# The 32 rounds of a gated delta-rule layer: unrolled code turned into a hardware loop of six rounds

## The chip, the cores and the metric

The kernel runs on one core of one Trainium2 chip. The core has five engines that run side by side, each with an instruction stream of its own: PE (matrix products), DVE (vector work), ACT (activations, copies out of PSUM), POOL (general work on SBUF) and SP (it issues the DMAs here). They meet only in semaphores: an instruction waits until a semaphore has reached a value, and raises another when it is done. The metric is the device time of one execution in microseconds (us), as the median of several.

## The reference

The input `x` is 4 sequences of 512 tokens of width 256. It is layer-normed, sent through a gated delta-rule attention `s` with 16 key/query heads and 32 value heads of width 128, and through a small gated feed-forward block whose weights come from a table of 16 numbers; the result is `x + s * silu(ffn)`. What fills the time is the attention:

```python
q, k, v, z = heads of xn @ W_qkvz.T          # per head of 128
q, k, v = silu(causal_conv_of_4_taps([q, k, v]))
beta, g = sigmoid(b), -exp(A_log) * softplus(a + dt_bias)
q, k = rmsnorm(q) / sqrt(128), rmsnorm(k) / sqrt(128)
# in chunks of 64 tokens, g summed up inside each chunk
decay = tril(exp(g_i - g_j))
M = stril(einsum(k_beta, k) * decay)
T = inverse(eye + M)                         # 64 x 64, lower triangular
v_c, k_cumdecay = T @ v_beta, T @ (k_beta * exp(g))
for each of the chunks in order:             # the state runs through them
    attn = (q_i @ k_i.T) * dec_i
    v_new = v_i - kcd_i @ state
    out_i = (q_i * exp(g_i)) @ state + attn @ v_new
    state = state * exp(g_last) + (k_i * exp(g_last - g_i)).T @ v_new
h = rmsnorm(out) * norm_w * silu(z)
s = h @ W_out.T
```

## The kernel before

A round is one key/query head `h` with its two value heads, for two of the four sequences (`par` 0 or 1). There are 16 x 2 = 32 rounds, and the order of the work on every engine is written out by hand: each engine's block defines helpers and a `body(R)`, and hands it to `rounds(eng, body)`. `R` is a `Round`: it turns the count of a semaphore inside one round into the count since the start, `self.it * per + (first + n)`, where `self.it = h * 2 + par`. Every `wait_ge` of the rounds has a target of this kind, through `R.at(...)` or through `R.use(...)` in the helpers `wait_open`, `wait_full` and `wait_read` (lines 209 to 227). In the kernel before, `h` and `par` are Python numbers, so each target is a constant in the instruction.

One round goes like this. `invert` (PE lines 439 to 445, ACT 785 and 807, DVE 1004, 1014, 1015) doubles the inverted blocks in five levels: PE makes the products `P1 = W U` (L439, L440), ACT copies them to SBUF (L785), PE makes the second products (L443, L445), DVE merges them into X (L1015) and transposes X (L1004); `Xs` is ACT's copy of half of X for the next second products. Beside this PE runs the projections of the following round (L407), ACT and DVE their convolution (L705 and L919) and SiLU. `zproj` (L427) and `keys_through` (L529) come next. `recur` walks the eight chunks: PE corrects the values with the state (L565), reads the output part (L573), DVE scales the new values (`Vn`, L1034), PE multiplies them by the keys (L591), DVE adds that to the decayed state (`St`, L1053; the decayed state `Sd` is POOL's, L1157). Last come `begin` of the following round (L457 to L470, DVE L980, L981, L989), the gating of the output (DVE L1074) and the output projection (PE L625, DVE L1083). Before the rounds stands the layer norm with the gates, behind them the feed-forward block.

Bank numbers are PSUM banks: semaphore `full4` says that PE has filled bank 4, `read4` that its reader is done with it. An instruction can carry one wait. Where it needs more, the others stand in semaphore instructions ahead of it on its queue; such a one can raise a semaphore too, as `dve.wait_ge(...)` and `dve.sem_inc(done, 1)` do together. The profile names them by the engine with a q: `DVEq L1077`.

Of the kernel before, what the change touches and what calls it, by code (L numbers as in the profile page):

```python
# [17 lines left out]
HQK, RATIO, HD, TAPS = 16, 2, 128, 4  # L18
# [12 lines left out]
NEG = -3.0e38  # L31
LEVELS = 6
WIDE = S // (BB * NC)

# [87 lines left out]
def build(nc, x, consts, resets_in, wqkvz, wba, convw, dtb, alog, normw, wout, lut, idx, out):  # L124
# [3 lines left out]
    with ExitStack() as ctx:  # L128
# [98 lines left out]

        def rounds(eng, body):

            for h in range(HQK):  # L230
                for par in range(2):
                    last = h == HQK - 1
                    body(Round(h, par, nxt=not last or par == 0, h_goes_on=not last))

        HEAD = Round(0, 0, head=True)

# [23 lines left out]
        def _(sp):  # L260
# [56 lines left out]
            def body(R):  # L317
# [26 lines left out]
                if R.par == 1 and R.nxt:  # L344
                    wait_full(sp, R, "z", 3)
                    load_wz(R.h + 1)

            rounds(sp, body)
            last = Round(HQK - 1, 1, nxt=False)
            wait_read(sp, last, "vt", 3)  # L350
# [12 lines left out]
        def _(pe):  # L363
# [48 lines left out]
            def lengths(R, i):  # L412
# [3 lines left out]
                for b in range(BB):  # L416
                    for c in range(NC):
                        n, odd = (b * NC + c) // 2, c % 2
                        m = pe.matmul(bank[odd * C:(odd + 1) * C, n * WIDE:(n + 1) * WIDE],  # L419
                                      sqk[:, i * BB + b, c * C:(c + 1) * C], ones[:, 0:WIDE], start=True, stop=True)  # L420
                m.then_inc(filled, 1)
# [223 lines left out]
            def body(R):  # L645
# [7 lines left out]
                outputs(R)  # L653

            rounds(pe, body)

# [20 lines left out]
        def _(act):  # L678
# [152 lines left out]

            begin(Round(0, 0))
            rounds(act, body)
            for g in range(B):
                for f in range(len(AHEAD) if g == 0 else 0, FT):
# [10 lines left out]
        def _(dve):  # L846
# [79 lines left out]
            def sums(bank, dst, scale, more):  # L926

                for odd in range(2):
                    src = bank[odd * C:(odd + 1) * C, 0:BB * NC // 2 * WIDE].rearrange("p (b c w) -> p b c w", b=BB, w=WIDE)
                    for a in range(RATIO):  # L930
# [372 lines left out]
```

## Time and profile before

| | |
|---|---|
| median of 3 runs | 2588.56 us (2588.13 to 2591.05) |
| the profiled execution | 2588.13 us, its span 2586.3 us |
| busy, share of the span | PE 94%, PEld 73%, POOL 70%, DVE 65%, ACT 58% |
| start of the first and of the last round (the small ACT instruction that opens a round) | 92.2 and 2378.6 us |
| one round, (2378.6 - 92.2) / 31 | 73.75 us |

The span runs from the first to the last instruction. PEld is the loading of weights into PE's array. Busy time counts only the engines' own work: instructions that set registers, branch or handle semaphores are not in it, so what they cost shows only as idle time of the engine behind them. The chain of waits is followed back from the last instruction, at each step to what released it; in it "issue" is time in which an engine waited for nothing that the profile shows.

### The profile page before, as it was taken

Reading aid. Unit: us, or ns where it says so; the run is one execution under the profiler, and the core shown is the slowest. Engines: PE = TensorE matmul, PEld = TensorE weight load, DVE = VectorE, ACT = ScalarE, POOL = GpSimd, SP = SyncE. Lnnn points to the kernel's source line nnn. Section 1 sums busy time; section 2 is a strip of 40 time slices with the busy share of each in tenths; the row PEclk is TensorE's granted clock in tenths of the full one; section 3 lists DMA queues with packets and bytes.
Section 4 is the critical chain, followed back from the end, with each engine's and each line's share of the span. In section 5 each row is a group of like instructions: output and inputs, shape, how many; then the busy total and the mean of one; then the engine's idle time right before and its main releaser. Section 6 shows DMA issues by size and latency. Waiting matters only on the chain.

```text
span 2586.3 us, 102174 instructions
## 1 busy us (share of the span) xinstructions
PE 2430.3 (94%) x44496; PEld 1880.6 (73%) x44496; DVE 1670.5 (65%) x2955; ACT 1493.0 (58%) x3237; POOL 1809.1 (70%) x1837
## 2 busy tenths in 40 slices
PE   4899999999999999999999999999999999999899
PEld 3677777777777777777777777777777777777544
DVE  6676666667766766667666666676667666765422
ACT  2765565665656656656556566665565666655211
POOL 2787777778877777788777777787777777877300
PEclk8899999999999999999999999999999999999999
DMA  3111111111111101111111101111111111111100
GB/s 112 42 29 35 38 33 25 26 42 29 37 35 37 38 17 34 33 42 29 35 38 34 26 25 42 30 37 35 38 38 20 31 33 42 29 36 27 37 27 17
DMA packets 71051, 89.94 MB, mean 35 GB/s; under 512 B 16720, under 2 KB 39376, under 8 KB 70480
## 3 DMA queue, kind: packets, MB, share of 16 engines
q1 hardware_dynamic: 70608, 83.40, 12.7%
q8 instruction: 355, 5.82, 1.0%
q14 instruction: 88, 0.72, 0.1%
HBM read 78.30 MB, written 5.08 MB: 32 GB/s over the span
## 4 chain that ended last, share of the span: by engine, by line
PE 62%; DVE 31%; issue 4%; ACT 1%; DMA 1%; DVEq 1%; POOL 0%; POOLq 0%; SPq 0%; ACTq 0%
PE ps_two L427 9%; DVE cacc L919 9%; PE ps_two L625 9%; DVE XW L1004 6%; PE ps_p L565 5%; DVE XW L1015 4%; PE ps_p L443 3%; PE ps_state L591 3%; PE ps_two L615 3%; PE ps_p L439 3%; PE ps_two L419 3%; DVE hT L1074 2%; PE ps_p L457 2%; DVE Vn L1034 2%; PE ps_p L573 2%
## 5 line engine op out<-in xcount | busy, mean ns | idle before, releaser
L1157 POOL TENSOR_TENSOR Sd<-St,el 128x512 f32<-128x512 f32 x192 | 201.3, 1048 | 508.7 <-ACT eg L731 410.5
L1195 POOL TENSOR_SCALAR hT<-idx_s,lutb 128x134 f32<-128x134 int32 x480 | 355.4, 743 | 27.1
L1034 DVE TENSOR_SCALAR Vn<-ps_p,bR 128x128 f32<-128x128 f32 x512 | 165.4, 349 | 265.8 <-PE ps_p L538 179.3
L807 ACT ACTIVATE Xs<-XW 64x512 f32<-64x512 f32 x320 | 201.1, 628 | 186.2 <-DVE XW L1015 177.6
L919 DVE SCALAR_TENSOR_TENSOR cacc<-ps_two,cw,cacc 128x1022 f32<-128x1022 f32 (+2 forms) x192 | 243.1, 1266 | 41.8 <-ACT cacc L705 31.4
L919 DVE SCALAR_TENSOR_TENSOR cacc<-ps_state,cw,cacc 128x1022 f32<-128x1022 f32 (+2 forms) x192 | 244.4, 1273 | 38.0 <-ACT cacc L705 24.1
L407 PE MATMUL ps_state<-xnT,w_qkv 128*128 128x256 f32 x1024 | 256.9, 394 | 5.9 <-DVEq L924 5.9
L407 PE MATMUL ps_two<-xnT,w_qkv 128*128 128x256 f32 x1024 | 255.0, 392 | 0.0
L439 PEld LDWEIGHTS ps_p<-XW,U 64*64 64x64 f32 x5120 | 170.1, 136 | 112.0 <-issue 111.7
L427 PE MATMUL ps_two<-xnT,w_z 128*128 128x512 f32 x512 | 244.9, 611 | 0.8
L439 PE MATMUL ps_p<-XW,U 64*64 64x64 f32 x5120 | 189.5, 222 | 52.4 <-DVE XW L1004 49.5
L625 PE MATMUL ps_two<-w_o,hT 128*128 128x256 f32 x1024 | 226.3, 379 | 0.0
L1004 DVE STREAM_TRANSPOSE XW<-XW 128x1024 f32<-128x1024 f32 x160 | 199.2, 1245 | 36.5 <-DVE XW L1015 31.5
L785 ACT ACTIVATE P<-ps_p 128x1024 f32<-128x1024 f32 x160 | 163.7, 1023 | 98.8 <-PE ps_p L440 98.5
L443 PEld LDWEIGHTS ps_p<-XW,P 64*64 64x64 f32 x5120 | 163.0, 134 | 69.1 <-issue 69.1
L407 PEld LDWEIGHTS ps_state<-xnT,w_qkv 128*128 128x128 f32 x1024 | 185.7, 191 | 37.1 <-DVEq L924 6.3
L826 ACT ACTIVATE P<-ps_p 128x128 f32<-128x128 f32 x256 | 67.4, 278 | 249.6 <-PE ps_p L543 249.6
L625 PEld LDWEIGHTS ps_two<-w_o,hT 128*128 128x128 f32 x1024 | 192.1, 190 | 24.8
L407 PEld LDWEIGHTS ps_two<-xnT,w_qkv 128*128 128x128 f32 x1024 | 184.6, 190 | 29.6
L565 PE MATMUL ps_p<-St,Kg 128*64 128x128 f32 x1792 | 161.4, 292 | 34.1 <-DVE St L1053 30.5
L1168 POOL TENSOR_TENSOR qg<-qg,kq 128x512 f32<-128x512 f32 x128 | 190.6, 1521 | 0.0
L440 PE MATMUL ps_p<-XW,U 64*64 64x64 f32 x5120 | 189.2, 222 | 0.2
(165 smaller groups left out, 6248.4 us busy)
## 6 DMA issues: line engine op xcount, KB each, us to landing
qg<-g_scratch SPq DMA_DIRECT2D x64, 512.0 KB, 7.5
g_st<-g_scratch SPq DMA_DIRECT2D x64, 256.0 KB, 5.8
w_qkv<-in_wqkvz SPq DMA_DIRECT2D x16, 512.0 KB, 3.8
w_z<-in_wqkvz SPq DMA_DIRECT2D x16, 256.0 KB, 3.1
w_o<-in_wout SPq DMA_DIRECT2D x16, 256.0 KB, 2.7
idx_s<-in_idx SPq DMA_DIRECT2D x32, 67.0 KB, 1.8
fw_scratch<-looked_up SPq DMA_DIRECT2D x32, 67.0 KB, 1.7
Kg<-in_x SPq DMA_DIRECT2D x2, 1024.0 KB, 6.1
```

The source lines that it names most:

```text
L407: m = pe.matmul(bank[:, t0:t0 + S // 2], w_qkv[:, k, kind * P:(kind + 1) * P], rows, start=(k == 0), stop=(k == KD - 1))
L427: m = pe.matmul(bank[:, :], w_z[:, k, a * P:(a + 1) * P], xnT[:, k, cols(R.par, b)], start=(k == 0), stop=(k == KD - 1))
L439: left = pe.matmul(banks[0][0][same, cols], U[same, 0, c, :], W[same, 0, c, :], start=True, stop=True)
L443: left = pe.matmul(banks[0][0][same, cols], P1[same, 0, c, :], X[same, 0, c, :], start=True, stop=True)
L565: m = pe.matmul(olds[b][0][r, 0:P], Kg[:, b, c, r], St[:, cur, b, a, :], start=False, stop=True, skip_group_check=True)
L625: m = pe.matmul(bank[:, b * D:(b + 1) * D], hT[:, t, b, 1 - a, :], w_o[:, a, :], start=(a == 0), stop=(a == RATIO - 1))
L807: act.activation(Xs[(1 - a) * C:(2 - a) * C], X[a * C:(a + 1) * C, 1], ACT.Copy).then_inc(s["x_c"], 1)
L919: dve.scalar_tensor_tensor(dst, both[n][:, :, 0:S - t], cw[:, kind, 3 - t:4 - t], dst, ALU.mult, ALU.add).then_inc(s["taps"], 1)
L1004: dve.transpose(flat(W), flat(X)).then_inc(xs, 1)
L1034: dve.tensor_scalar(Vn[:, cur, b], bank[:, 0:P], bR[:, R.par, b, c:c + 1], None, ALU.mult).then_inc(done, 1)
L1157: pool.tensor_tensor(Sd[:, :, :, :], St[:, c % 2, :, :, :], el[:, R.par, :, :, c].unsqueeze(3).broadcast_to([P, BB, RATIO, P]), ALU.mult). ...
L1195: m = pool.tensor_scalar(slots[k], idx_s[:, :], float(k), lutb[:, k:k + 1], ALU.is_equal, ALU.mult)
```

## The change

`rounds` no longer calls the body 32 times with numbers. It opens a hardware loop on the engine, with a counter `g` in a register that runs from 0 to 4, and the loop's body holds three heads, so six rounds; the 16th head's two rounds stand behind the loop, with constants.

```diff
@@ -31,6 +31,7 @@
 NEG = -3.0e38
 LEVELS = 6
 WIDE = S // (BB * NC)
+GROUP = 3
@@ -227,10 +228,12 @@
         def rounds(eng, body):
 
-            for h in range(HQK):
-                for par in range(2):
-                    last = h == HQK - 1
-                    body(Round(h, par, nxt=not last or par == 0, h_goes_on=not last))
+            with eng.Fori(0, (HQK - 1) // GROUP) as g:
+                for u in range(GROUP):
+                    for par in range(2):
+                        body(Round(g * GROUP + u, par))
+            for par in range(2):
+                body(Round(HQK - 1, par, nxt=(par == 0), h_goes_on=False))
```

The engines' own instructions and their order stay. Since `h` is now `g * 3 + u`, every target in the loop is a register's value, and instructions that compute it stand in the stream: `REGISTER_ALU` is one such computation, `ISA` several in one instruction. They can carry a wait themselves, and then take the place of a semaphore instruction. The loop body of six rounds has 607 REGISTER_ALU and 86 ISA on PE, 454 and 84 on DVE, 265 and 84 on ACT, 159 and 77 on POOL, 1 and 70 on SP; semaphore instructions are 234 on PE where six rounds had some 375, and 221 on DVE where they had some 327. Each engine ends an iteration with a compare-and-branch to the loop's head. Since lines are added, L1053 of before is L1056 after, and so on (3 more behind the changed place).

The rows below show three places word for word, each engine's stream with the semaphores that a row waits for. The rows of before fold the semaphore instructions into the row behind them.

DVE in `recur`, chunks 1 and 2 of a round (`kn` and `rk` are key lengths, `full6` is PE's new part of the state, `sd_c` POOL's decayed state). Before:

```order
L932 TENSOR_SCALAR kn<-ps_two 64x8 [waits full1]
L932 TENSOR_SCALAR kn<-ps_two 64x8 x3
L1053 TENSOR_TENSOR St<-Sd,ps_state 128x256 [waits n2_c,sd_c,full6]
L1053 TENSOR_TENSOR St<-Sd,ps_state 128x256
L1034 TENSOR_SCALAR Vn<-ps_p,bR 128x128 [waits st_c,full4]
L1034 TENSOR_SCALAR Vn<-ps_p,bR 128x128 [waits full5]
L946 RECIPROCAL rk<-kn 128x16 [waits n2_c]
L949 TENSOR_TENSOR bR<-rk,sc 128x16 [waits ld_round,n2_c]
L1053 TENSOR_TENSOR St<-Sd,ps_state 128x256 [waits sd_c,full6]
```

The same stretch after, from the key lengths' last rows to the addition of chunk 2:

```order
L942 ISA
L221 REGISTER_ALU [waits n2_c]
L1050 ISA [waits full6]
L1056 TENSOR_TENSOR St<-Sd,ps_state 128x256 [waits sd_c]
L1056 TENSOR_TENSOR St<-Sd,ps_state 128x256
...
L952 TENSOR_TENSOR bR<-rk,sc 128x16 [waits ld_round]
L221 REGISTER_ALU
L1050 REGISTER_ALU [waits full6]
L1056 TENSOR_TENSOR St<-Sd,ps_state 128x256 [waits sd_c]
L1056 TENSOR_TENSOR St<-Sd,ps_state 128x256
```

The wait for `full6`, which the addition itself carried, now stands on a register instruction ahead of it, and the addition carries the wait for `sd_c`. In chunk 1 one instruction more stands between the key lengths and the addition.

PE at the second products of a level (`read2` and `read3`: ACT has copied the first products; `x_c`: ACT's `Xs` is there; `read4`, `read5`: the banks are free). Before:

```order
L407 MATMUL ps_state<-xnT,w_qkv 128x256 [waits read6]
L407 MATMUL ps_state<-xnT,w_qkv 128x256 x2
L443 MATMUL ps_p<-XW,P 64x64 [waits read4,read5,x_c,read2,read3]
L445 MATMUL ps_p<-Xs,P 64x64
```

After:

```order
L215 REGISTER_ALU
L410 MATMUL ps_two<-xnT,w_qkv 128x256 [waits read0]
L410 MATMUL ps_two<-xnT,w_qkv 128x256 x2
L227 REGISTER_ALU
L227 REGISTER_ALU [waits read2]
L485 REGISTER_ALU [waits read3]
L215 REGISTER_ALU [waits x_c]
L215 REGISTER_ALU [waits read4]
L446 MATMUL ps_p<-XW,P 64x64 [waits read5]
```

Before, three semaphore instructions held these waits, and the last of the three was the one for `read2` and `read3`. Now two register instructions and one semaphore instruction follow the wait for `read3`.

DVE in `begin`, between the two halves of U and X (`normed_o`: the gating of the old round's output is written). After:

```order
L1077 SCALAR_TENSOR_TENSOR hT<-ps_two,gpar,z 128x512 [waits full1]
L221 ISA [waits normed_o]
L983 SCALAR_TENSOR_TENSOR U<-ps_state,DB 128x256 [waits full6]
L984 SCALAR_TENSOR_TENSOR XW<-ps_state,DB 128x256
L221 ISA
L983 SCALAR_TENSOR_TENSOR U<-ps_state,DB 128x256 [waits full7]
```

Before, one semaphore instruction stood at the first ISA's place and nothing at the second's. That semaphore instruction is still there, folded into the ISA's row: the ISA stands behind it.

## Rows read from the trace of the kernel before

**Rows 1.** The page's busy times, and engines of the chain of waits.

```profile
PE 2430.3 (94%) x44496; PEld 1880.6 (73%) x44496; DVE 1670.5 (65%) x2955; ACT 1493.0 (58%) x3237; POOL 1809.1 (70%) x1837
...
PE 62%; DVE 31%; issue 4%; ACT 1%; DMA 1%; DVEq 1%; POOL 0%; POOLq 0%; SPq 0%; ACTq 0%
```

**Rows 2.** Chain of waits, levels 1, 2 and 5 of a round: start, us, what.

```profile
1202.47 0.20 PE ps_p L443
...
1209.35 0.20 PE ps_p L443
...
1210.44 0.08 PE ps_p L445
1210.56 0.08 issue
...
1212.83 1.17 DVE cacc L919
...
1214.23 1.29 DVE cacc L919
...
1228.84 0.20 PE ps_p L443
```

**Rows 3.** Chain of waits, chunks 2 and 4, `begin` and the output projection.

```profile
1244.71 0.64 PE ps_state L591 x16
...
1245.38 0.43 DVE St L1053
...
1250.38 0.03 issue
1250.40 0.02 DVEq L1077
1250.42 0.09 issue
1250.51 0.02 DVEq L1047
1250.54 0.04 issue
...
1262.15 0.03 issue
1262.18 0.02 DVEq L1077
1262.20 0.09 issue
1262.29 0.26 DVE U L980
...
1266.76 6.91 PE ps_two L625 x32
```

**Rows 4.** ACT in order of time, levels 1, 2 and 5.

```profile
1201.13 1.02 ACT L785 ACTIVATE P<-ps_p 128x1024 f32<-128x1024 f32 x1 [1.88 <-PE ps_p L440]
...
1208.00 1.02 ACT L785 ACTIVATE P<-ps_p 128x1024 f32<-128x1024 f32 x1 [0.48 <-PE ps_p L440]
...
1227.11 1.02 ACT L785 ACTIVATE P<-ps_p 128x1024 f32<-128x1024 f32 x1
```

**Rows 5.** Waits over the whole span: us in total, times, longest.

```profile
POOL Sd L1157 <- ACT eg L731: 410.5, 31, 13.9
...
DVE St L1053 <- POOL Sd L1157: 10.2, 32, 0.6
```

**Rows 6.** DMA: the larger instruction queue; a small transfer's us from issue to landing.

```profile
q8 instruction: 355, 5.82, 1.0%
...
sc<-sc_scratch SPq DMA_DIRECT2D x64, 8.0 KB, 1.7
```

**Rows 7.** DVE and ACT in order of time, around a round's first work.

```profile
1203.76 0.06 DVE L1014 MEMSET carry<- 128x1 f32 x1 [3.15 <-PE ps_p L445]
...
1274.91 1.02 ACT L785 ACTIVATE P<-ps_p 128x1024 f32<-128x1024 f32 x1 [1.88 <-PE ps_p L440]
```

## The prediction

> **What bounds the kernel now.** I read the page's busy line and the engines of the chain first, then the chain inside one round, then ACT's order of time where the chain runs close past it, and last the waits and the DMA queues. The first gives the picture: PE is busy 94% of the span, yet only 62% of the chain is PE and 31% is DVE [rows 1]. So a round is a relay. PE works for DVE, DVE for PE, and PE's projections only fill the time between. No engine's total decides; the handovers do. The chain inside a round shows what a handover costs. Where a DVE instruction carries the wait itself, it starts 0.03 us after the PE work that it waited for (1244.71 + 0.64 = 1245.35, then 1245.38). Where one semaphore instruction stands between (DVEq L1077 ahead of U), the gap is 0.03 + 0.02 + 0.09 = 0.14 us. Where two stand there (L1077, then L1047), it is 0.03 + 0.02 + 0.09 + 0.02 + 0.04 = 0.20 us, with the roundings 0.20 to 0.21 [rows 3]. These small pieces are the only thing that this change touches, and 30 of the 32 rounds are in the loop.
>
> **What stays.** Each engine does the same work in the same order; both programs have two rounds with constants at the end. Matmul count, DMA bytes and buffers are as before, so the sum has only three kinds of terms: register instructions, waits that changed their holder, and the loop's four jumps back.
>
> **The price of a register instruction.** The trace of before has none on these engines. The nearest row is the second semaphore instruction: 0.21 - 0.14 = 0.07 us. Its own visible length, 0.02 us, is the low end, and the whole step from one to the next, 0.02 + 0.09 = 0.11 us, the high one [rows 3]. Below nothing it can't go by itself. I take 0.07 us, since it is what an additional one costs in the same place, and 0.10 us for an ISA that computes several values, between 0.07 and the 0.11 of a whole step.
>
> **Where it is hidden.** PE gets (607 + 86) / 6 = 115 register instructions a round, DVE 90, ACT 58, POOL 39. Most stand behind an instruction that is long under way: DVE's register for the second tap stands behind a tap of 1.29 us [rows 2], the one for the wait on `xs` behind the merge. The sequencer executes them meanwhile, and none of these costs anything as long as the work behind which they stand is longer than they are. POOL stands idle for up to 13.9 us a round ahead of its first decayed state (410.5 us in 31 waits), so its 39 x 0.07 = 2.7 us are covered [rows 5]. What counts is a register instruction between a wait that the sequencer holds and the next work, on the chain.
>
> **Where it shows**, per round:
> - Levels 2 and 3, DVE. Between the third tap of one kind and the first of the next stand two semaphore instructions, and now a register instruction behind them. The gap is 1214.00 to 1214.23 now, and DVE works almost without pause there [rows 2]. 2 x 0.07 = 0.14 us (0.04 to 0.22). Level 4 has it too, but the chain leaves DVE for PE ahead of it.
> - Levels 1 and 2, PE at L443. ACT's copy ends at 1201.13 + 1.02 = 1202.15 and 1208.00 + 1.02 = 1209.02 [rows 4]; L443 starts at 1202.47 and 1209.35 [rows 2], 0.32 and 0.33 us later. Two steps of about 0.11 and a start of 0.03 need 0.25 of it (ACT's raising of `read3`, PE's wait), so 0.08 is free. Three instructions now follow the wait for `read3` where none did: 3 x 0.07 - 0.08 = 0.13, twice 0.26 us (0 to 0.50). In level 5 the copy ends at 1228.13 and L443 starts at 1228.84, 0.71 us later: hidden. In levels 3 and 4 DVE is the later one.
> - `recur`, DVE. In chunk 1 a register instruction and an ISA stand where one semaphore instruction stood: 0.07 + 0.03 = 0.10 us. In chunk 2 the addition loses its own wait for `full6`: the sequencer wakes, computes and hands the addition over, 0.14 us behind PE where it was 0.03 [rows 3], so 0.11 us, and one register more hides behind Vn. Behind the addition are PE's state products, which now come that much later, with the whole chain. In chunk 4 one more register instruction stands behind the gating: 0.07 us. In chunks 3, 5 and 6 the count on the chain is as before. Together 0.28 us (0.15 to 0.43).
> - `begin`, DVE: the ISA between `normed_o` and U, ahead of the `on` that releases PE: 0.10 us (0.02 to 0.15).
>
> The sum is 0.14 + 0.26 + 0.28 + 0.10 = 0.78 us a round, 30 x 0.78 = 23.4 us; the ends are 0.2 and 1.3 us, so 6 and 39 us.
>
> **The jumps back.** Five iterations have four. Code comes in over two queues: the first moved 5.82 MB in 355 packets, 16.4 KB each, in 1.0% of 16 engines' span, so 0.010 x 16 x 2586.3 / 355 = 1.17 us a packet; the small transfers of 8 KB land 1.7 us after their issue [rows 6]. If the code at the loop's head must be fetched, PE stands for about 1.7 + 1.2 = 2.9 us, less what is queued. Ahead of the jump PE still has the output projection, one run of 6.91 us [rows 3], of which a good part is in its queue when the sequencer reaches the jump. DVE is idle for 3.15 us ahead of a round's first merge and ACT for 1.88 us ahead of its first copy [rows 7]; their last work of a round carries its own waits, so their sequencers come early to the jump. I take 0.5 us each, 2 us, with ends of 0 and 4 x 2.9 = 12 us. The Trainium skill, Runtime: NRT & Kernel Launch, section Instruction fetch mechanics, says that a taken branch out of the small window of loaded code forces a fetch before the engine goes on; by that rule the four fetches are certain, and only the cover decides. Its page Advanced Engine Details and Errata, section Control Flow Timing, gives about 108 ns for a compare-and-branch, which would be 0.4 us for four; no row here shows one.
>
> **The forecast**: 2588.1 + 23.4 + 2 = 2613.5 us, against the profiled execution's own 2588.13 us, which lies 0.4 us under the median; so 2614 us, slower by 1.0%.
>
> **The rivals.**
> - All of it is hidden (2590 us). For it speaks that PE is 94% busy and that the queues run ahead; against it, that the chain shows the same small pieces at each handover with a semaphore instruction in front, so they aren't hidden today. It needs a register instruction at the low end, and slack at L443.
> - Faster: waits change to the better holder. In chunk 5 POOL's decayed state comes last (10.2 us in 32 waits [rows 5]); before, a semaphore instruction held this wait, now the addition does: 0.11 us less. At the merges of levels 1, 2 and 5 the wait for the bank that fills last is now the instruction's own, worth up to 0.06 us each, the 0.08 that the chain shows ahead of a merge, behind PE's L445 [rows 2], less some 0.02. That is 0.11 + 0.18 = 0.29 us a round, 30 x 0.29 = 8.7 us, so 2579 us if registers are free. It decides once the terms above stay under 0.12 us a round. The low ends already sum to 0.2, so this needs all of them to be wrong.
> - Much slower: cover fails. DVE has about 72 more instructions a round than before (90 less the 18 semaphore instructions that went), 72 x 0.07 = 5.0 us; if a quarter of them shows, that is 1.25 us a round on top of the 23.4: 30 x 1.25 = 37 us, 2613.5 + 37 = 2651 us. The jumps lead to a similar place by the rule of the Trainium skill named above. In rows: the round's first 3.8 us on PE use up more than one packet of code, and if three packets come one after the other with nothing loaded ahead, a jump costs 3 x 2.9 = 8.7 us, four cost 35 us, 2588 + 24 + 35 = 2647 us. For both speaks that nothing in the trace shows a jump; against them, the idle times of DVE, ACT and POOL at these places.
>
> **How the numbers follow.** The forecast's case (2594 to 2640 us) has 0.62, all hidden 0.13, faster 0.07, much slower 0.18. A measurement of this kernel can tell about 0.2%, 5 us, from no change: faster 0.07, same 0.14, slower 0.79. The range leaves out the faster rival and what lies beyond the much slower one with a few us more: 2587 to 2666 us.
>
> **What would show it.** In the profile after, the instruction counts of the engines stay, PE's share falls to 93%, and POOL's and DVE's busy us don't move. A round within an iteration lasts 73.8 + 0.8 = 74.6 us, all 30 alike, and the last two as before. The start of St in chunk 2 lies 0.14 us behind PE's L591 instead of 0.03; the gap between the taps is 0.30 instead of 0.23; L443 starts 0.45 us behind the end of ACT's copy. The four rounds behind a jump are at most 3 us longer than the others. The forecast is wrong if rounds are as long as before (then the register instructions are free), if a few of the gaps grow by 0.3 us or more (the price is wrong), or if the excess sits at the four jumps, behind the sixth, twelfth, eighteenth and twenty-fourth round.

## The result, and the profile after

The changed kernel takes 2644.51 us (median of 4 runs, 2644.47 to 2650.55); the kernel before takes 2588.84 us (2588.13 to 2591.05) beside it. The ratio is 1.0224, with a 95% interval from 1.0209 to 1.0239: slower by 56 us, where 25 were forecast. The direction was right and the time lies inside the stated range, but the change is more than twice the one forecast.

The page of the changed kernel: the busy line and the chain by engines. They answer to [rows 1].

```profile
PE 2454.5 (93%) x44496; PEld 1890.7 (72%) x44496; DVE 1660.8 (63%) x2955; ACT 1495.7 (57%) x3238; POOL 1810.3 (68%) x1837
...
PE 70%; DVE 20%; issue 6%; DMA 1%; ACT 1%; DVEq 1%; POOL 1%; SPq 0%; POOLq 0%; ACTq 0%
```

The counts of the engines' instructions are as before but for one, and the busy times are so within 1%. The one is on ACT: a load of an activation table (1.28 us), which the loop's head now holds ahead of the first round too. The first level of the first round lasts 10.15 us instead of 8.25, and 8.26 when PE alone loops. The chain has moved: DVE's share fell from 31% to 20%, PE's rose from 62% to 70%, and "issue" from 4% to 6%. So it is not more work that ends later. The relay now waits for PE at places where it used to wait for DVE.

Two figures of each round were worked out from the starts of PE's first products of a level (L439 before, L442 after): the four stretches from one level's first product to the next, and what remains from level 5 to the next round. Medians of rounds 9 to 30, in us:

| | levels 1 to 4 | level 5, recurrence, next begin | second products behind ACT's copy, levels 1 / 2 / 3 / 4 / 5 |
|---|---|---|---|
| before | 25.85 | 47.84 | 0.25 / 0.26 / 0.29 / 0.29 / 0.65 |
| after | 26.59 | 48.41 | 0.52 / 0.52 / 0.52 / 0.52 / 0.70 |

"Levels" and "the rest" below mean these two sums. A steady round is thus 0.74 + 0.57 = 1.31 us longer, over 30 rounds 39 us. The other 17 us are irregular. They lie mostly in the three rounds around each jump: 75.9, 77.4 and 76.2 us around the first one, against some 75.05 in a steady round.

The chain of waits of the changed kernel in a steady round, ahead of the second products (start, length, what):

```profile
857.59 1.49 PE ps_state L410 x6
859.08 0.16 issue
859.24 0.24 PE ps_p L446
```

L446 is L443 of before. In [rows 2] it followed PE's own work; now 0.16 us of "issue" stand in front of it, with nothing under way on PE. The sequencer's own records show what it does there: the last of ACT's signals is raised at 858.76 us, and from 858.77 us on five control instructions start 0.092 us apart before the first weights can be loaded, at 859.21 us. In the kernel before, one semaphore instruction stands there.

### The profile page after: what moved, and what is told of

The parts are those of the page before. It is cut to its first block, busy times and chain, and to the rows that moved or that the text cites. A ratio compares the mean times of both kernels' runs of the same rounds, so it can differ in the third digit from the quotient of the medians.

```text
span 2643.0 us, 110109 instructions
## 1 busy us (share of the span) xinstructions
PE 2454.5 (93%) x44496; PEld 1890.7 (72%) x44496; DVE 1660.8 (63%) x2955; ACT 1495.7 (57%) x3238; POOL 1810.3 (68%) x1837
## 4 chain that ended last, share of the span: by engine, by line
PE 70%; DVE 20%; issue 6%; DMA 1%; ACT 1%; DVEq 1%; POOL 1%; SPq 0%; POOLq 0%; ACTq 0%
PE ps_two L430 9%; PE ps_two L628 8%; DVE XW L1007 6%; PE ps_p L568 5%; PE ps_state L410 4%; PE ps_two L410 4%; DVE XW L1018 4%; PE ps_p L446 4%; PE ps_p L443 4%; PE ps_p L448 4%; PE ps_p L442 3%; PE ps_state L594 3%; PE ps_two L618 3%; DVE hT L1077 2%; PE ps_two L422 2%
## 5 line engine op out<-in xcount | busy, mean ns | idle before, releaser
L442 PEld LDWEIGHTS ps_p<-XW,U 64*64 64x64 f32 x5120 | 167.8, 135 | 112.3 <-issue 112.3
L446 PEld LDWEIGHTS ps_p<-XW,P 64*64 64x64 f32 x5120 | 169.4, 135 | 99.2 <-issue 98.5
L442 PE MATMUL ps_p<-XW,U 64*64 64x64 f32 x5120 | 186.5, 221 | 52.9 <-DVE XW L1007 37.8
L446 PE MATMUL ps_p<-XW,P 64*64 64x64 f32 x5120 | 189.8, 221 | 22.2 <-issue 12.1
L448 PE MATMUL ps_p<-Xs,P 64*64 64x64 f32 x5120 | 190.4, 222 | 0.9 <-issue 0.8
```

Of the source, the lines that this page charges most:

```text
L442: left = pe.matmul(banks[0][0][same, cols], U[same, 0, c, :], W[same, 0, c, :], start=True, stop=True)
L446: left = pe.matmul(banks[0][0][same, cols], P1[same, 0, c, :], X[same, 0, c, :], start=True, stop=True)
L448: right = pe.matmul(banks[1][0][same, cols], P1[other, 1, c, :], Xs[other, c, :], start=True, stop=True)
```

## Experiments

**Which engine's loop costs.** Two kernels, each with the loop on a part of the engines and the rest unrolled. (TensorE is PE, VectorE DVE, ScalarE ACT and SyncE SP.)

```diff
-            with eng.Fori(0, (HQK - 1) // GROUP) as g:
+            if eng is nc.tensor:        # the second kernel: is not
+                with eng.Fori(0, (HQK - 1) // GROUP) as g:
...
+            else:
+                for h in range(HQK - 1):
```

The loop on TensorE alone. 

> Only PE runs the hardware loop; DVE, ACT, POOL and SP are unrolled with constants as before. Theory A (the loss is PE's: its register instructions behind the wait for read3 in levels 1 to 4, 0.74 us a round, and its code that has to be fetched at the four jumps, some 4.2 us each): 2589 + 30 x 0.75 + 4 x 4.2 = 2628 us, with each of the four rounds behind a jump 2 to 3 us longer than the others. Rival B (the loss is spread evenly over the engines, most of it the register instructions of DVE and ACT): under 2610 us. Rival C (the jumps cost time because all five engines fetch at once): the rounds behind a jump are as long as their neighbours.

Measured: 2631.84 us (2627.61 to 2632.61), ratio 1.0159 (1.0142 to 1.0176), 4 us above theory A. The levels take 26.79 us, the rest 47.99.

The loop on the four others. 

> The complement: DVE, ACT, POOL and SP run the loop, PE is unrolled with constants. Theory A: what is left is recur, begin and the taps on DVE, about 0.57 us a round and nothing at the jumps: 2589 + 17 = 2606 us. Rival B: over 2625 us. Rival C: the rounds behind a jump stay longer here too, by 2 us or more.

Measured: 2597.91 us (2596.57 to 2599.66), ratio 1.0035 (1.0024 to 1.0047), 8 us under theory A. The levels take 25.74 us (0.11 less than before), the rest 48.20, and no round behind a jump stands out. The sixth round of each iteration does, by 0.35 us: DVE's first merge starts that much later, in all five iterations, also in the one without a jump behind it. It is 1.7 us in all, and its cause stays open. So 43 of the 56 us come from TensorE's loop, and 9 from all the others together. VectorE, to which the prediction gave two thirds of a round's sum (0.52 of 0.78), costs nothing in the levels. In the rest of the round the four engines cost 0.36 us, where the forecast for recurrence and begin was 0.38.

**The order of TensorE's waits.** In the loop kernel, the waits ahead of the second products are reordered, so that the wait for the readers of the first products, which ACT's copy ends, comes last:

```diff
+                    pe.wait_ge(s["x_c"], R.at(2 * lv, 0, 10))
+                    banks = [wait_open(pe, R, "p2", (lv, b)) for b in range(BB)]
                     for b in range(BB):
                         wait_read(pe, R, "p1", (lv, b))
-                    pe.wait_ge(s["x_c"], R.at(2 * lv, 0, 10))
-                    products([wait_open(pe, R, "p2", (lv, b)) for b in range(BB)], False)
+                    products(banks, False)
```

> The changed kernel, with PE's waits ahead of the second products asked for in another order: x_c, read4 and read5 first, read2 and read3, which come last, at the end. So only one instruction follows the wait that ends last. Theory A: the gap from the end of ACT's copy to L446 falls from 0.52 to under 0.33 us in levels 1 to 4, 0.19 to 0.22 us each, 30 x 0.8 = 24 us: 2620 us. Rival E (the mere number of register instructions counts, in whatever order): 2644 us, since it is the same number.

Measured: 2623.58 us (2621.66 to 2624.39), ratio 1.0133 (1.0116 to 1.015). No instruction was taken away, and 21 us went, close to the 24 of theory A. The second products stand 0.27 to 0.31 us behind ACT's copy again, and the levels take 25.74 us, as with PE unrolled. One row tells the same: the time in which PE's weight load waits for nothing that the profile shows, ahead of the second products (total, times, longest). The kernel before:

```profile
PEld ps_p L443 <- issue: 69.1, 160, 1.4
```

The changed kernel:

```profile
PEld ps_p L446 <- issue: 98.5, 165, 2.0
```

The changed kernel with the waits reordered:

```profile
PEld ps_p L446 <- issue: 74.6, 165, 1.6
```

29.4 us more by the change, 23.9 of them gone by the order.

**Control instructions put into the unrolled kernel.** The same price without any loop or register: the kernel before with three more semaphore increments in every level, once behind the waits of the second products and once ahead of them.

```diff
-                    products([wait_open(pe, R, "p2", (lv, b)) for b in range(BB)], False)
+                    banks = [wait_open(pe, R, "p2", (lv, b)) for b in range(BB)]
+                    for _ in range(3):
+                        pe.sem_inc(s["tiled"], 1)
+                    products(banks, False)
```

Behind. 

> The kernel before, unrolled, with three more semaphore increments of TensorE's sequencer in each of the levels 1 to 4, behind the last wait ahead of the second products: 12 in a round. In the trace of the loop on all engines, control instructions that stand behind an open wait start 0.092 us apart on TensorE. Theory A (what the loop costs in a steady round is control instructions behind a wait that ends last, of whatever kind): 4 levels x 3 x 0.092 = 1.1 us a round, over 32 rounds 35 us, so about 2624 us, and the L443 products start some 0.28 us later behind the ACT copy than the 0.25 to 0.29 us of before. Rival B (the price belongs to register waits alone, or the slack in front of these products hides it): 2589 us.

Measured: 2629.21 us (2627.91 to 2630.99), ratio 1.0155 (1.0138 to 1.0171), 40 us more. (There are 15 increments in a round, since level 5 has them as well; 12 are on the path of levels 1 to 4.) The second products start 0.59 us behind the copy, 0.34 later than in levels 1 and 2 of before: 0.11 us for each increment on average. (Their records start 0.15 us apart, and the first weight load stands closer behind the last of them than it stood behind the wait.) Theory A holds, 5 us above its figure. Its row:

```profile
PEld ps_p L443 <- issue: 109.1, 162, 1.9
```

That is 40.0 us above the 69.1 of before, as much as the kernel lost. The price hangs on the place, not on the kind: an instruction that only raises a semaphore costs at least as much as a register instruction.

Ahead. 

> The kernel before with the same three increments in each level, but ahead of the waits of the second products, where TensorE's sequencer waits anyway. Theory A (only what stands behind the last wait costs): no change, 2589 us within 2 us. Rival B (each instruction costs wherever it stands): as much as with the increments behind the waits, near 2624 us.

Measured: 2602.49 us (2597.56 to 2603.51), ratio 1.0054 (1.0038 to 1.0071). Neither theory holds. In rounds 10 to 19 the kernel is as fast as before (73.66 us), so the increments themselves are hidden, and in rounds 2 to 9 and 22 to 30 it is 0.3 to 1.7 us longer. There the second products, 0.94 us from first to last start elsewhere, take up to 1.77, with one pause inside. Added over all levels this excess is 12.9 us, nearly the 13.7 that were lost. It comes back after some 20 rounds. With 2829 recorded PE instructions a round, against 2814, the code moves on by 13 instructions a round counted modulo 256, and 256 / 13 is 19.7.

**The same rounds at another place of the code.** Nothing in a round is changed, and 90 increments stand once at the start of PE's program, where it waits for constants.

```diff
+            for _ in range(90):
+                pe.sem_inc(s["tiled"], 1)
             pe.wait_ge(s["ld_const"], 16 * n_const)
```

> The kernel before, with 90 increments once at the start of TensorE's program, where TensorE waits for the constants; its rounds hold what they held. In the run with the increments ahead of the waits the rounds were 1.2 us longer only where the program stood some 20 to 110 instructions further on, counted modulo 256: in rounds 1 to 8 and again in 22 to 30, with a stop of up to 0.8 us inside the second products, and none between. Theory F (TensorE's code comes in pieces of 16 KB, 256 instructions of 64 B, and a product phase of 256 instructions that begins at a bad place of a piece stops for the next one): the 90 increments put nearly all rounds at the bad place, since a round is 2814 recorded instructions, 2 less than 11 x 256; each round would be 0.5 to 1.2 us longer, together 15 to 37 us: about 2615 us. Rival G (the 15 increments in each round cost what they cost where they stand): 2589 us.

Measured: 2608.02 us (2606.61 to 2609.5), ratio 1.0069 (1.0052 to 1.0086). The first half of the rounds lasts 74.3 to 75.5 us, the last ten 73.8 to 74.5, and the excess inside the second products sums to 20.3 us over all levels (0.4 in the kernel before). PE in order of time, one row of round 6 (start, length, instruction, idle before it):

```profile
489.61 0.21 PE L445 MATMUL ps_p<-XW,P 64*64 64x64 f32 x1 [0.71 <-issue]
```

This product is in the middle of a run of 64 with all its operands there, and PE stands 0.71 us ahead of it for nothing that the profile shows. What moved is only where in the 16.4 KB pieces of code it lies. Counting the recorded PE instructions (weight loads, products and control) from the start of the program tells which place that is. In a run of 64 products, wherever two neighbours start more than 0.25 us apart, the later one has the number 193 or 194 modulo 256: in all 30 such pauses of this run, in all 20 of the run with the increments ahead, and in all 3 of the kernel before. That the pauses hang on the place is shown; that the next piece had not arrived is the reading of it, since the trace doesn't say which engine a packet of code was for. The Trainium skill, Runtime: NRT & Kernel Launch, section Instruction fetch mechanics, says that code is refilled in blocks of 16 KiB, 256 instructions, and that crossing a boundary is mostly hidden. By that the period of 256 agrees. The cost is small in the kernel before (0.4 us in the second products, some 5 in the first), but in this run it is 18 us more. In the changed kernel the excess inside the second products sums to 7.0 us, and in the loop with the reordered waits to 10.4.

**The jumps.** PE's branch at L231 in the changed kernel (count: shortest, median and longest in ns, first and last start). The shortest, 83 ns, is the one that isn't taken; the four taken ones last 3.36 to 3.92 us:

```profile
L231 PEldq COMPARE_BRANCH  x5: 83/3552/3922, 542.6 to 2359.5; - x5
```

The chain of the changed kernel at the first jump:

```profile
538.29 6.91 PE ps_two L628 x32
545.20 1.76 issue
546.96 0.24 PE ps_p L442
```

The branch starts at 542.6 us, inside the output projection, which ends at 545.20 and covers 2.6 us. Then 1.76 us pass with nothing queued, and a further 0.59 us in the next level.

On the other engines the branch itself is short, under 0.07 us, but the instruction at the loop's head comes late. ScalarE and VectorE at the first jump, the branch and the first control instruction of the next iteration:

```profile
L231 ACTq COMPARE_BRANCH  x1: 45/45/45, 539.2 to 539.2; - x1
...
L231 ACTq MOVE  x1: 29/29/29, 543.4 to 543.4; - x1
...
L231 DVEq COMPARE_BRANCH  x1: 63/63/63, 545.3 to 545.3; - x1
...
L231 DVEq FUSED_REGOPS  x1: 85/85/85, 548.1 to 548.1; - x1
```

Neither waits for a semaphore. Over the four jumps the head comes 2.7 to 3.0 us behind VectorE's branch, 3.8 to 4.2 behind ScalarE's and 4.9 to 5.6 behind POOL's, but 0.2 behind SyncE's. So VectorE, ScalarE and POOL stall at a jump as PE does. Theirs cost nothing, since these engines then wait for PE anyway: with these four looped and PE unrolled, no round behind a jump was longer.

First, a hint to the hardware that the loop goes back (`hint_back_edge=True` on every engine's loop). 

Measured: 2640.13 us (2638.94 to 2641.29), ratio 1.0197 (1.018 to 1.0214). PE's branch with the hint:

```profile
L231 PEldq COMPARE_BRANCH  x5: 88/572/1395, 541.8 to 2351.0; - x5
```

PE's taken branches fell from 3.36 to 3.92 us to 0.45 to 1.40, and the head comes 0.35 to 0.49 us behind the branches of VectorE, ScalarE and POOL. The peaks around the jumps went (75.4 to 76.1 us), but most other rounds grew from some 75.05 to 75.1 to 75.5, which took back a good part of it. The medians place it: the levels are as in the changed kernel, and level 5, recurrence and begin take 48.53 us instead of 48.41. What is paid for there was not found. So theory A is right on the branch, which a hint alone shortens, and rival D is out; but only 4 of the 17 us went.

Then the number of jumps, by the constant `GROUP`: 1 gives 14 jumps, 5 gives 2.

```diff
-GROUP = 3
+GROUP = 1
```

> The loop of the change with one round in its body per parity instead of the three groups of before: many more jumps back, 14 instead of 4, and the same instructions in each round. Theory A (each taken jump of TensorE costs about 4.2 us, because 3.5 us pass in its compare-and-branch and more in the rounds beside it, whatever the length of the body): 2644.5 + 10 x 4.2 = 2686 us, with 14 taken branches of about 3.5 us on TensorE. Rival B (the cost comes from a body that is too long to be kept, and goes in a short one): between 2625 and 2645 us, with taken branches well under 1 us.

Measured: 2671.09 us (2668.05 to 2675.86), ratio 1.0321 (1.0303 to 1.0338), 15 us under theory A.

> The loop of the change with five groups of rounds in its body: 2 jumps back instead of 4. Theory A (each jump of TensorE has its price, whatever the body's length): 2 jumps less, at the 4.2 us that the rounds around each jump showed, 2636 us; at the 2.66 us of each of the ten further jumps with the short body, 2639 us. Rival K (the price goes by the length of the body, as more code is passed over): 2644 us or above.

Measured: 2640.32 us (2639.06 to 2640.54), ratio 1.0193 (1.0176 to 1.021). PE's branch, with 14 jumps:

```profile
L231 PEldq COMPARE_BRANCH  x15: 83/3506/3840, 241.2 to 2386.1; - x15
```

With 2 jumps the taken branches last 3.34 and 4.02 us. ScalarE at the first of the 14 jumps:

```profile
L231 ACTq COMPARE_BRANCH  x1: 45/45/45, 237.8 to 237.8; - x1
L231 ACTq MOVE  x1: 29/29/29, 238.0 to 238.0; - x1
```

The body's length changes nothing in PE's stall, 3.3 to 4.0 us with bodies of some 5,800, 17,400 and 29,000 recorded PE instructions, so for PE the number of jumps counts. On the other engines the length decides whether there is a stall. ScalarE's and POOL's is gone with the short body (336 and 197 recorded instructions, the head 0.2 us behind the branch), VectorE's stays (432 instructions, 2.7 us or more), and SyncE has one only with the long body (3.2 us). Ten more cost 26.6 us, two fewer saved 4.2: 2.7 and 2.1 us each, below the 4.2 that the rounds around them had suggested. In the kernel with 14 jumps 7.3 of the 26.6 us are pauses inside the second products (14.3 us against 7.0), and the steady rounds of the kernel with 2 jumps are up to 0.4 us longer; a change of the body also moves the code. So a jump is worth 2 to 3 us, and these runs don't part it further. Without those pauses the ten jumps cost 1.9 us each.

**VectorE's order, in the unrolled kernel.** If control instructions at a handover cost this much, some of them cost already in the kernel before. One row of its waits is the transposition behind the merge (total, times, longest):

```profile
DVE XW L1004 <- DVE XW L1015: 31.5, 128, 0.6
```

0.25 us at each of 128 levels, for two increments and a wait. The first kernel puts the transposition ahead of the increments and also delays the release of the third tap's banks until the next first tap is issued:

```diff
+                    if lv < LEVELS - 1:
+                        dve.wait_ge(xs, R.at(1 + 2 * lv, 0, 11))
+                        turn()
...
-                    if lv < LEVELS - 1:
-                        turn()
...
-                        taps(R, lv - 2, (3,))
+                        taps(R, lv - 2, (3,), release=False)
+                    if R.nxt and lv < LEVELS - 1:
+                        taps(R, lv - 1, (1,))
+                    if R.nxt and lv > 1:
+                        let_go(R, lv - 2)
```

> The kernel before, unrolled, with VectorE's order mended: the transposition is issued right behind the merge, and the increments that release banks stand behind it; the release of the third tap's banks stands behind the next first tap. Theory A (VectorE's control instructions between merge, transposition and taps are on the path of levels 1 to 4, as the mirror of what the loop adds): the gaps of about 0.2 us in front of the transposition go in four levels, 0.8 us a round, over 32 rounds 26 us, so about 2563 us; the chance that it is half of that is large, since TensorE's slack in front of the first products is small. Rival B (VectorE is off the path there): 2589 us.

Measured: 2589.94 us (2588.7 to 2591.26), ratio 1.0003 (0.9993 to 1.0012). Nothing, as the rival said, but for another reason. Levels 1 and 2 are 0.2 us shorter each, levels 3 and 4 as long as before (6.34 us), and the rest is 0.5 us longer. The chain of the page:

```profile
PE 74%; DVE 16%; ACT 6%; issue 3%; DMA 1%; DVEq 0%; POOLq 0%; SPq 0%; POOL 0%; ACTq 0%
```

ACT has 6% of it where it had 1%: PE's projections (L407) now wait for a bank that is released one tap later, and that tap waits for ACT. So the first half of the edit was run alone. 

> The kernel before with only the first half of the edit to VectorE's order: the transposition right behind the merge, and the increments that release banks behind it. The release of the third tap's banks stays ahead of the next first tap. Theory H (in the run with both halves, the gain of the first was eaten by the second, because a bank came free only once the next tap could be dispatched, 0.24 us later): levels 1 to 4 shorten by up to 0.2 us each, 0.8 us a round, at most 26 us: about 2568 us. Rival J (TensorE's own queue with the taps' conv products is as long as VectorE's chain, so nothing goes): 2589 us.

Measured: 2563.23 us (2562.43 to 2564.45), ratio 0.9899 (0.9882 to 0.9915), 26 us under the kernel before and the fastest of all. VectorE in order of time:

```profile
1209.04 0.73 DVE L1015 COPY_PREDICATED XW<-cst,ps_p 128x512 f32<-128x512 int32 x1
1209.80 1.25 DVE L1004 STREAM_TRANSPOSE XW<-XW 128x1024 f32<-128x1024 f32 x1
```

The gap is 0.03 us, and each of the four levels is 0.2 us shorter (25.03 us together). PE's share of the page's chain rose from 62% to 79%, and DVE's fell from 31% to 16%.

**Both edits together.** Unrolled, with TensorE's waits in the other order too. 

> The kernel before, unrolled, with the transposition first as above and with TensorE's waits ahead of the second products in the order x_c, bank releases, and last the wait for the first products' readers. Theory H: a little below the transposition alone, since in unrolled code a wait costs TensorE's sequencer some 0.05 to 0.09 us each and 3 are moved ahead: about 2560 us. Rival J: 2589 us.

Measured: 2575.71 us (2574.53 to 2578.13), ratio 0.9949 (0.9933 to 0.9966), 12.5 us slower than without the new order, where theory H had a small gain. The order of the built program shows why. With constants the waits of one instruction are rearranged when the program is built, and the waits for the readers of the first products stood last already. The edit brought them to the front:

```
-L443 MATMUL ps_p<-XW,P 64x64 [waits read4,read5,x_c,read2,read3]
+L443 MATMUL ps_p<-XW,P 64x64 [waits read2,read3,read5,x_c,read4]
```

The second products now start 0.36 us behind ACT's copy instead of 0.25 to 0.29. The same line of code helps in the loop and hurts outside it: what counts is which wait stands last in the built program.

In the loop. 

> The loop of the change with both edits, TensorE's waits in the other order (alone it measured 2623.6 us) and the transposition first. Theory H: as much less as the transposition brings to the unrolled kernel, so 2600 to 2610 us, still above the kernel before because of the jumps. Rival J: 2623 us.

Measured: 2603.33 us (2601.1 to 2604.07), ratio 1.0051 (1.0034 to 1.0068). The levels take 24.93 us, 0.1 less than in the best unrolled kernel, and the rest 48.52. Together that is 0.24 us a round less than in the kernel before, so the steady rounds no longer cost anything. What is left above it is irregular: pauses inside the second products sum to 14.8 us here, and the jumps are as before. And with the hint. 

> The loop with both edits of the order (2603.3 us) and the hint on its back edge. Theory L (the hint's 0.3 us a round was paid through control instructions in the chain of the levels that the other order has moved ahead of the last wait, so only its gain is left, 4 x 3 to 4 us): about 2590 us. Rival M (the cost in the steady rounds stays as it was, 9 of 13 us): about 2599 us.

Measured: 2602.65 us (2598.62 to 2605.04), ratio 1.005 (1.0033 to 1.0067). No gain that the runs can tell. PE's taken branches last 0.37 to 1.43 us, and the round with the jump has no peak, but the second round behind it still stands up to 1.4 us above its neighbours. The median rest of a round is 0.06 us longer, and the pauses inside the second products sum to 16.9 us. Theory L is not borne out. Whether the price is that of the first hint or that of the code's new place, these runs don't part. With both edits the looped kernel is within 0.5% of the kernel before, and 40 us behind the unrolled kernel with the transposition first.

## Why the prediction missed, step by step

- **Levels, PE at L443: the step that failed.** The term was two levels by 0.13 us, 0.26 a round. It assumed 0.08 us of slack behind ACT's copy and took levels 3 and 4 to be DVE's. Measured are four levels, 0.27, 0.26, 0.23 and 0.23 us, 0.98 together. Of that each level gets 0.04 us back at the merge, whose wait is now its own (0.16 instead of 0.20 us behind PE), and 0.025 at the start of ACT's copy, so that 0.72 is left of the sum, by these medians, and 0.74 was measured. The slack was a misreading: the 0.32 us between [rows 4] and [rows 2] end at a piece of the chain that does not begin with the first product. In order of time the first one stands 0.07 us earlier, in the kernel before:

```profile
1202.40 0.27 PE L443 MATMUL ps_p<-XW,P 64*64 64x64 f32 x1
```

That is 0.25 us behind the copy's end at 1202.15, just what the prediction's own two steps and start need. So nothing is free, and every instruction that is added shows in full, at 0.09 us rather than 0.07. In levels 3 and 4 the merge of the kernel before starts 0.20 us behind PE's last product, as in levels 1 and 2. PE's chain was as late there as DVE's, which the chain of waits names alone, so PE's growth showed at once.
- **Levels, taps on DVE (0.14): not on the path.** The tap gap grew from 0.24 to 0.31 us, as forecast, but with the four other engines looped and PE unrolled the levels did not grow at all. The two level terms summed to 0.40; measured are 0.74.
- **Recurrence and begin (0.28 + 0.10 = 0.38): 0.57.** The four other engines' part is 0.36, close to the term; PE's loop alone adds 0.15, which the prediction had at nothing. That 0.36 and 0.38 agree is in part luck. The starts of St behind PE's last product, in medians with the four engines looped, are 0.10, 0.09 and 0.09 us later in chunks 1, 2 and 4 (forecast 0.10, 0.11 and 0.07), but also 0.10 later in chunk 3, which had nothing, and 0.06 earlier in chunk 5. That is 0.33 with chunk 6, so about 0.03 is left for begin, where 0.10 was said. The rows of DVE's waits show two of the pieces. The kernel before:

```profile
DVE St L1053 <- DVE kn L932: 6.9, 31, 0.2
```

The changed kernel, and behind it the wait for POOL's state, which was 10.2 us in [rows 5]:

```profile
DVE St L1056 <- DVE kn L935: 9.8, 31, 0.3
...
DVE St L1056 <- POOL Sd L1160: 7.3, 29, 0.3
```

Chunk 1 has 2.9 us more in 31 rounds, 0.09 a round. The wait of chunk 5 has 2.9 us less, which is the gain that the faster rival named; it was real, and too small to turn the sum.
- **The jumps (4 x 0.5 = 2 us): mis-sized.** The count of jumps gives 2 to 3 us each, 8 to 11 us, inside the bounds of 0 to 12 but far from the value taken. Added up directly, the four rounds that end in a jump and the first levels behind them are 10.0 us longer. That a taken branch forces a fetch, the rule cited from the Trainium skill, agrees: 3.36 to 3.92 us on PE against 83 ns when it isn't taken, and 2.7 to 5.6 us on DVE, ACT and POOL until the loop's head starts. What failed is PE's cover. The prediction had a good part of PE's output projection of 6.91 us hide the fetch, but only the 2.6 us left of it when the branch started do so, and the fetch is longer than the 2.9 us worked out. For DVE and ACT the cover held: their idle time hides the stall.
- **Terms that were missing**: pauses inside the second products, 7.0 us over the changed kernel, from where the code lies; 1.7 us for the table load ahead of the first round, and 1.7 in the sixth rounds.

The account: 39 us in steady rounds, 8 to 11 at the jumps, 7 in pauses, 3 in the two small terms, so 57 to 60 against the 56 measured. It overshoots because the upper figure of the jumps holds pauses of its own, and because the first products have some 3 us less of them than in the kernel before. The measured time lies near the 2647 to 2651 us of the rival "much slower", but not by its mechanisms: DVE's added instructions cost nothing in the levels, and the jumps 8 to 11 us instead of 35. Of the signs that the prediction named, the St of chunk 2 and the tap gap came about nearly as said (0.09 us later where 0.11 was said, and 0.31). A round was 75.05 us instead of 74.6, L443 stood 0.52 behind the copy instead of 0.45, and the rounds at a jump were up to 2.5 us longer, with the rounds beside them longer too.

Open is what PE's loop pays in level 5, the recurrence and begin (0.15 us a round), what delays DVE's merge in the sixth rounds, and why the hint lengthens most rounds.

## What to carry to other kernels

At each handover, count the control instructions that an engine's sequencer must still execute after the signal that arrives last, of whatever kind; each cost about 0.1 us on the path here, and the same ones ahead of that signal cost nothing by themselves. Put the wait that arrives last at the end, and look in the built program whether it is there. When two chains end together, size an edit on both. Take the start of an instruction from the rows in order of time, not from a piece of the chain. And read the waits of a long unrolled kernel for such gaps before looping it: the row of 31.5 us was worth 26.

## What the runs showed of the hardware

- An unrolled program can lose 18 us (0.7%) by 90 instructions at its start, through pauses of up to 0.7 us in dense runs of small products. All 53 such pauses over 0.25 us in three unrolled runs stand at the same place of 256 recorded instructions. Two variants of a kernel that differ by a few instructions should be told apart with this in mind.
- A taken branch of TensorE lasts 3.3 to 4.0 us with a body of 2, 6 or 10 rounds. On ScalarE and VectorE the record of the branch lasts 0.04 to 0.06 us, but the loop's head starts 2.7 us or more behind it. It starts 0.2 us behind where the body is short, 336 instructions on ScalarE and 197 on POOL. Look at the first instruction behind a branch, not only at the branch.
